# Graph attention: value copies and finishes moved between ScalarE, VectorE and GpSimd

**Profile.** One profiled execution on the slowest core, in us unless ns is written; L12 is line 12 of the kernel. 1 busy time (PEld: TensorE's weight loads), 2 busy tenths in 40 slices (PEclk: granted clock), 3 DMA queues, 4 the chain that ended last, 5 costly groups with the idle time before them and its releaser, 6 DMA issues.

```text
span 363.8 us, 7663 instructions; the slowest of 8 cores (360.8 to 363.8 us)
## 1 busy us (share of the span) xinstructions
PE 353.0 (97%) x2816; PEld 311.1 (86%) x2816; DVE 295.9 (81%) x975; ACT 163.0 (45%) x365; POOL 119.3 (33%) x202
## 2 busy tenths in 40 slices
PE   5999999999999999999999999999999999999994
PEld 4998899899899899899689789789789789878883
DVE  4779899899978868899968699799689997546785
ACT  2333535234343134135446621524431737967892
POOL 3100690593390482591492000000000118101122
PEclk9899999999999999999999999999999999999998
DMA  7999850200200300220011003200000000000111
GB/s 154 218 235 247 243 191 4 65 0 2 66 2 2 128 2 1 67 65 2 2 21 46 0 1 117 80 2 0 2 0 0 3 0 2 1 2 26 47 48 67
DMA packets 9620, 19.62 MB, mean 54 GB/s; under 512 B 1648, under 2 KB 6640, under 8 KB 9456
## 3 DMA queue, kind: packets, MB, share of 16 engines
q1 hardware_dynamic: 9584, 19.14, 19.1%
HBM read 17.57 MB, written 1.57 MB: 53 GB/s over the span
## 4 chain that ended last, share of the span: by engine, by line
PE 95%; DMA 2%; DVE 1%; ACT 1%; issue 1%; SPq 0%; DVEq 0%
PE bank L119 23%; PE bank L121 22%; PE bank L120 22%; PE bank L361 5%; PE bank L436 4%; PE bank L437 4%; PE bank L557 3%; PE bank L638 3%; PE bank L405 3%; PE bank L624 2%; PE bank L646 2%; DMA features<-in_x 2%; PE bank L427 1%; PE bank L420 1%; PE bank L548 0%
## 5 line engine op out<-in xcount | busy, mean ns | idle before, releaser
L119 PE MATMUL bank<-weights_high,hT 128*128 128x384 f32 x285 | 99.9, 350 | 0.0
L121 PE MATMUL bank<-weights_high,hT 128*128 128x384 f32 x285 | 95.8, 336 | 0.0
L120 PE MATMUL bank<-weights_low,hT 128*128 128x384 f32 x285 | 95.5, 335 | 0.0
L119 PEld LDWEIGHTS bank<-weights_high,hT 128*128 128x128 f32 x285 | 53.6, 188 | 1.0
L120 PEld LDWEIGHTS bank<-weights_low,hT 128*128 128x128 f32 x285 | 53.7, 188 | 0.9
L121 PEld LDWEIGHTS bank<-weights_high,hT 128*128 128x128 f32 x285 | 53.5, 188 | 0.0
L964 DVE TENSOR_TENSOR proj<-bank,directed_bias 128x384 f32<-128x384 f32 x72 | 38.6, 550 | 8.3 <-PE bank L121 8.1
L119 PE MATMUL bank<-hT,weights_high 128*128 128x512 f32 x108 | 44.2, 409 | 0.1
L121 PE MATMUL bank<-hT,weights_low 128*128 128x512 f32 x108 | 42.1, 390 | 0.0
L120 PE MATMUL bank<-hT,weights_high 128*128 128x512 f32 x108 | 42.1, 389 | 0.0
L739 ACT ACTIVATE h<-h,shift,rstd 128x384 f32<-128x384 f32 x24 | 17.0, 706 | 46.0 <-POOL shift L1383 46.0
(11 more groups left out here) (130 smaller groups left out, 721.3 us busy)
## 6 DMA issues: line engine op xcount, KB each, us to landing
raw_weights<-in_weights SPq DMA_DIRECT2D x17, 576.0 KB, 5.1
out<-features SPq DMA_DIRECT2D x8, 192.0 KB, 1.9
directed_bias<-in_directed_bias SPq DMA_DIRECT2D x1, 1152.0 KB, 18.2
features<-in_x SPq DMA_DIRECT2D x4, 192.0 KB, 4.4
features<-in_x SPq DMA_DIRECT2D x1, 768.0 KB, 13.3
raw_weights<-in_weights SPq DMA_DIRECT2D x3, 192.0 KB, 6.4
directed_bias<-in_directed_bias SPq DMA_DIRECT2D x3, 192.0 KB, 12.5
directed_gamma<-in_directed_gamma SPq DMA_DIRECT2D x1, 576.0 KB, 10.1
```

Source lines behind the costliest of these rows:

```text
L119: pe.matmul(out, left[0], right[0], start=start, stop=False)
L120: pe.matmul(out, left[0], right[1], start=False, stop=False)
L121: return pe.matmul(out, left[1], right[0], start=False, stop=stop)
```

**Timings so far.**

| | us |
|---|---|
| median of 2 runs | 377.82 |
| lowest and highest run | 365.47, 390.18 |
| the profiled execution's own time | 365.52 |
| its span, slowest core | 363.8 |
| spans of the other cores | 360.8 to 363.5 |
| PE busy in the span | 353.0 (97%) |
| DVE busy | 295.9 (81%) |
| ACT busy | 163.0 (45%) |
| POOL busy | 119.3 (33%) |

**Computes.**

```python
def layernorm(x):  # over the features
    return (x - mean) / sqrt(var + 1e-5)

h = maximum(layernorm(x), 0)
x = x + directed_0(h, adj)        # softmax(h h^T / sqrt(384)) * adj, renormalised; three projections
h = maximum(layernorm(x), 0)
x = x + directed_1_2(h, adj)      # two such layers
h = maximum(layernorm(x), 0)
x = x + bilinear_3_4(h, adj)      # two bilinear layers
h = maximum(layernorm(x), 0)
# attention, 12 heads of 32 features, split_heads: (B, 12, 128, 32)
q, k, v = split_heads(h @ Wq + bq), split_heads(h @ Wk + bk), split_heads(h @ Wv + bv)
scores = einsum('bhqd,bhkd->bhqk', q, k) / sqrt(32) + beta * adj[:, None]
scores = where(adj[:, None] > 0, scores, -9e15)
probs = softmax(scores, axis=-1)
x = x + merge_heads(einsum('bhqk,bhkd->bhqd', probs, v))
```

**Modification.** Six edits. In the attention the values of the second half (four copies from PSUM to SBUF) are made by VectorE and counted by a semaphore of their own, and the last value product stands behind unit 13 in place of unit 12. Each finish of a graph stands in VectorE's even unit, behind the score copies that follow the burst's unit, in place of the odd one. Of the last graph's two additions, the first is on GpSimd. In the opening VectorE normalises the second graph and takes the first transposed state before the statistics of the third graph, and the normalisation of the third graph and its transposes come later. TensorE's first score product of the second graph stands ahead of the transposes.

```diff
--- before.py
+++ after.py
@@ -66,7 +66,7 @@
 FILLS_BEFORE = [(n, f"{what}{g}") for g in range(GROUP) for n, what in ((0, "V"), (1, "T"))]
 FILLS_AHEAD = {2: [(1, "M2")]}
 FILLS_AFTER = {0: [(1, "M0")], 1: [(1, "M1")], 2: [(1, "M3")], 3: [(1, "M4")], 4: [(1, "M5")],
-               6: [(1, "V0")], 8: [(1, "V1")], 10: [(1, "V2")], 12: [(1, "V3")]}
+               6: [(1, "V0")], 8: [(1, "V1")], 10: [(1, "V2")], 13: [(1, "V3")]}
 RINGS = [FIRST_FILLS[bank::2] for bank in range(2)]
 RINGS += [[(0, "V1"), (0, "V3")], [(0, "V2")]]
 CONTEXT_BANKS = (2, 3)
@@ -246,8 +246,9 @@
         minus_edge_ready = sem("minus_edge_ready")
         q_bias_ready, ones_ready, masked_part_done, edge_bias_ready, bias_added = (
             sem("q_bias_ready"), sem("ones_ready"), sem("masked_part_done"), sem("edge_bias_ready"), sem("bias_added"))
-        qk_in_psum, qk_ready, head_value_in_psum, head_value_ready = (
-            sem("qk_in_psum"), sem("qk_ready"), sem("head_value_in_psum"), sem("head_value_ready"))
+        qk_in_psum, qk_ready, head_value_in_psum, head_value_ready, late_value_ready = (
+            sem("qk_in_psum"), sem("qk_ready"), sem("head_value_in_psum"), sem("head_value_ready"),
+            sem("late_value_ready"))
         heads_in_psum, heads_ready, head_exp_done = sem("heads_in_psum"), sem("heads_ready"), sem("head_exp_done")
         pT_in_psum, pT_ready_act, pT_ready_dve = sem("pT_in_psum"), sem("pT_ready_act"), sem("pT_ready_dve")
         out_in_psum, inv_sum_done, head_out_ready, y_ready, last_y_ready, last_in_psum = (
@@ -293,7 +294,11 @@
                 return qk_ready, n * MIXES + g + 1
             if what[0] == "T":
                 return hT_ready, nth(FIRST_A + n, g)
-            return {"V": head_value_ready, "O": head_out_ready}[what[0]], nth(n, g)
+            return value_taken(n, g) if what[0] == "V" else (head_out_ready, nth(n, g))
+
+        def value_taken(n, g):
+
+            return (late_value_ready, g + 1) if n else (head_value_ready, g + 1)
 
         @block.sync
         def _(sp):
@@ -342,10 +347,9 @@
                 load_weights(layer)
             for n in range(HALVES):
                 for g in range(GROUP):
+                    sp.wait_ge(y_ready, nth(n, g))
                     if (n, g) == LAST_GRAPH:
-                        sp.wait_ge(last_y_ready, SETS)
-                    else:
-                        sp.wait_ge(y_ready, nth(n, g))
+                        sp.wait_ge(last_y_ready, 1)
                     sp.dma_start(graphs_of(out, graph(n, g), 1), features[:, graph(n, g):graph(n, g) + 1, :])\
                       .then_inc(out_stored, 16)
             sp.wait_ge(out_stored, 16 * GRAPHS)
@@ -375,8 +379,9 @@
                     for part in (0, 1):
                         pe.matmul(into, hT_of(0, c, 0)[part], w[0][:, c, :], start=(c == 0 and part == 0), stop=False)
                     if c == 0:
+                        high_score(0, 1)
+                    if c == 1:
                         transpose_h(0, 2)
-                        high_score(0, 1)
                 for c in range(CHUNKS):
                     pe.wait_ge(*((first_low_done[c], 1) if c < CHUNKS - 1 else (split_done, 1)))
                     last = pe.matmul(into, hT_of(0, c, 0)[0], w[1][:, c, :], start=False, stop=(c == CHUNKS - 1))
@@ -650,7 +655,7 @@
             def outputs(graph_nth):
 
                 n, g = graph_nth // GROUP, graph_nth % GROUP
-                pe.wait_ge(head_value_ready, nth(n, g))
+                pe.wait_ge(*value_taken(n, g))
                 ring_free(n, f"O{g}")
                 pe.wait_ge(pT_ready_act, (graph_nth + 1) * SETS)
                 pe.wait_ge(pT_ready_dve, (graph_nth + 1) * SETS)
@@ -870,8 +875,9 @@
                     take_probsT(v)
                     if v + SETS < UNITS:
                         head_exponent(v + SETS)
-                    for item in FILLS_AFTER.get(v, ()):
-                        take(*item)
+                    for n, what in FILLS_AFTER.get(v, ()):
+                        if what[0] != "V":
+                            take(n, what)
 
             def take_first_high(c):
                 at = first_chunk(c)
@@ -1273,6 +1279,11 @@
                 dve.tensor_copy(probsT[:, g % 2, tiles[-1], :, :],
                                 probsT_bank[1][:, 0:ROWS * NODES].rearrange("p (k n) -> p k n", k=ROWS)).then_inc(pT_ready_dve, 1)
 
+            def take_late_value(n, g):
+                dve.wait_ge(head_value_in_psum, nth(n, g))
+                dve.tensor_copy(head_value[:, n, g, :, 0:HEAD],
+                                ring_of(n, f"V{g}")[:, 0:FEATS].rearrange("p (k n) -> p k n", k=HEADS)).then_inc(late_value_ready, 1)
+
             def finish(n, g):
 
                 wide = ring_of(n, f"O{g}")[:, 0:HEADS * WIDE].rearrange("p (k n) -> p k n", k=HEADS)
@@ -1298,9 +1309,10 @@
                     dve.wait_ge(inv_sum_done, nth(n, g) + part)
                     dve.tensor_tensor(normed, wide[:, :, :, 0:HEAD], sums.unsqueeze(3).to_broadcast([P, ROWS, TILES, HEAD]), ALU.mult)\
                        .then_inc(head_out_ready, 1)
-                    dve.wait_ge(bias_added, nth(n, g))
-                    dve.wait_ge(head_out_ready, nth(n, g) + part)
-                    dve.tensor_tensor(at, normed, at, ALU.add).then_inc(last_y_ready, 1)
+                    if part:
+                        dve.wait_ge(bias_added, nth(n, g))
+                        dve.wait_ge(head_out_ready, nth(n, g) + part)
+                        dve.tensor_tensor(at, normed, at, ALU.add).then_inc(last_y_ready, 1)
 
             def attention():
                 residual(FIRST_A - 1, 0)
@@ -1318,10 +1330,13 @@
                 for v in range(UNITS):
                     if v % SETS == 0 and v + SETS < UNITS:
                         take_head_scores(v + SETS)
+                    for n, what in FILLS_AFTER.get(v - 1, ()):
+                        if what[0] == "V":
+                            take_late_value(n, int(what[1]))
                     take_probsT(v)
                     if v % SETS == 0 and v + SETS < UNITS:
                         take_head_scores(v + SETS + 1)
-                    if v % SETS and v > SETS:
+                    if v % SETS == 0 and v:
                         finish((v // SETS - 1) // GROUP, (v // SETS - 1) % GROUP)
                 finish_last()
 
@@ -1331,13 +1346,13 @@
             first_stats(1)
             first_norm(0)
             first_var(1)
+            first_norm(1)
+            take_hT_low(0, 0)
             first_stats(2)
             first_var(2)
-            first_norm(1)
-            take_hT_low(0, 0)
-            first_norm(2)
             split_first_low(0)
             take_hT_low(0, 1)
+            first_norm(2)
             split_first_low(1)
             split_first_low(2)
             first_stats(3)
@@ -1446,11 +1461,12 @@
                 add_bias(1)
                 for n in range(HALVES):
                     for g in range(GROUP):
-                        if (n, g) != LAST_GRAPH:
-                            at = features[:, graph(n, g), :]
-                            pool.wait_ge(bias_added, nth(n, g))
-                            pool.wait_ge(head_out_ready, nth(n, g))
-                            pool.tensor_tensor(at, h[:, n, g, :], at, ALU.add).then_inc(y_ready, 1)
+                        at, normed = features[:, graph(n, g), :], h[:, n, g, :]
+                        if (n, g) == LAST_GRAPH:
+                            at, normed = (row.rearrange("p (c j n) -> p c j n", c=ROWS, j=ROW_TILES)[:, :, 0:TILES, :] for row in (at, normed))
+                        pool.wait_ge(bias_added, nth(n, g))
+                        pool.wait_ge(head_out_ready, nth(n, g))
+                        pool.tensor_tensor(at, normed, at, ALU.add).then_inc(y_ready, 1)
 
             pool.memset(ident[:, :], 0.0).then_inc(built, 1)
             pool.memset(minus_half[:, :], -0.5).then_inc(built, 1)
```

**Forecast.** The prediction took TensorE to bound nearly everything, busy 353.0 of the 363.8 us span. Opening 0.6 us plus end 1.7 us gave 2.3 us off 365.5 us: 363.2 us, range 361.3 to 365.4 us.

**Effect.** The kernel needs nearly the same time, 0.25% less.

| | before | changed |
|---|---|---|
| median, us | 365.33 (42 runs) | 364.13 (43 runs) |
| lowest, us | 364.07 | 363.25 |
| ratio to before, 95% interval | | 0.9975 (0.9966 to 0.9983) |
| span, slowest core, us | 363.8 | 363.0 |
| spans of the cores, us | 360.8 to 363.8 | 360.4 to 363.0 |

The time fell by 0.25%, 0.0025 x 365.3 = 0.9 us (the two medians are 1.2 us apart). The 364.13 us lie in the forecast range, but the forecast gain was 2.3 us, more than twice the measured one. Some executions, one of the two behind the 377.82 us that stood before the change among them, are disturbed and some per cent longer, so the ratios, and the times given for the experiments, are of undisturbed executions alone.

A forecast was written before the change was run, and what follows sets the result against it.

The forecast's parts named there:

- TensorE bounds nearly everything, so moved copies are worth only what it waits for: Whole kernel: TensorE busy 353.0 of 363.8 us; moved copies gain only TensorE's waits plus what stands behind its last matmul.
- The last full burst starts 0.6 us sooner: End: last value product one unit later, its copy on VectorE; last full output burst starts about 0.6 us sooner.
- Finish 0.7 us and first addition 0.75 us off VectorE's last chain: End: seventh graph's finish moves under the last transposes, about 0.7 us; first half's addition goes to GpSimd, 0.75 us.
- the whole end term: End: 0.6 + 0.7 + 0.75 = 2.05 us; 0.6 to 0.8 us if TensorE's 1.30 us pause stays; 1.7 us taken.
- The opening keeps 0.6 us: the second graph's transposes 1.5 us sooner, the first product 1.2 us: Opening: second graph normalised first, transposes from 8.91 to about 7.4 us, first product 1.2 us earlier; 0.6 us kept.
- VectorE becomes what TensorE waits for, 0.6 us in each pair of units: Attention: extra copies and earlier finishes make TensorE wait for VectorE in seven later pairs, 4.2 us, ending at 367.4 us.

**Why the prediction was wrong in size.**

**Main cause.** The forecast was a gain of 2.3 us, and 0.9 us was measured. The loss is at the end of the kernel. TensorE's last ten output matmul records belong to a new 256-instruction block of its program, and in the changed kernel they wait 1.2 to 2.1 us for that block. The finish that was moved out of VectorE's last stretch and the addition that was given to GpSimd shorten a chain that runs beside this wait. With both undone and all else of the change kept, the kernel was not slower (0.9959 of the time before, interval 0.9944 to 0.9974, against 0.9967, 0.9954 to 0.9979, for the full change). When 24 dummy instructions were taken out of the opening, so that the block boundary fell behind the last matmul, the pause vanished and the changed kernel took 362.2 us, 0.9928 of the time before (0.9907 to 0.9949).

**"TensorE bounds nearly everything, so moved copies are worth only what it waits for."** Right. Four more copies on VectorE and four fewer on ScalarE cost nothing. Busy time went from 295.9 to 297.7 us on VectorE, and on all eight cores the only waits of TensorE listed behind 300 us are pauses that no engine ended.

**"The last full burst starts 0.6 us sooner."** Right. The bursts of the sixth and seventh graph start 4.29 us apart instead of 4.88 us, 0.59 us less. This comes from the value copies on VectorE and the later last value product, since it is also there with the finishes put back (4.19 us) and not with the opening alone changed (4.89 us). It is the part of the end that arrived.

**"Finish 0.7 us and first addition 0.75 us off VectorE's last chain."** Right as lengths, and wrong as a gain. The prediction saw the pause of 1.30 us, said that only 0.6 to 0.8 us counts if it stays, and then took 1.7 us, between that and the 2.05 us of the case without it. That is the step that failed: it counted 1.1 of the 1.45 us of finish and addition although nothing in the change could move the pause. Of this 1.45 us nothing arrived. The row of the last ten matmuls showed them ending at 360.44 us, and VectorE came free at about the same time, 360.5 us. Two chains of one length had to be read as a maximum and not as a mean. Without the pause the whole end term was there. From the start of the last burst to VectorE's last result it is 3.71 us on all eight cores of the kernel before, and 2.25 us on all eight of the changed kernel, both with 24 instructions fewer: 1.46 us, against 1.45 forecast. With the pause the changed kernel has 3.62 to 4.53 us there and the kernel before 3.71 to 3.78 us. The times agree. The changed kernel and the kernel before, both with 24 instructions fewer, are 0.67% apart, 2.4 us; less the 0.4 us of the opening that is 2.0 us, against 2.05 us in the sum. With the pause, 0.9 - 0.4 = 0.5 us.

**"The opening keeps 0.6 us: the second graph's transposes 1.5 us sooner, the first product 1.2 us."** The size fits, perhaps by luck: the mechanism is not shown. The opening alone measured 0.9988 of the time before (0.9978 to 0.9999), 0.4 us on the slowest core, but the mean span of the eight cores did not fall (361.9 us against 361.7 us). The forecast read the 8.91 us of one core. On the five cores of that execution that kept TensorE's full clock the transposes started at 7.65 to 8.34 us and the first three-part product at 11.2 to 11.9 us; with the opening alone changed all eight are at 11.4 to 12.2 us. The other three, with the clock at 0.50 for 3.4 us, were at 13.4 to 13.7 us. So the new order gained against these three and lost a little against the five. Such a fall of the clock is too rare to be the usual source of the 0.4 us (9 of the 288 core spans of the kernel before that were taken beside these runs have a mean granted clock under 0.9945, as these three do); what makes the slowest core faster stays open. The reason given for what is lost again, ScalarE's late conversion of the third weight matrix, holds on some cores only. On the slowest core of the changed kernel both large conversions run back to back from 15.68 us, and what takes the gain back is the load of the last chunk of the first matrix (TensorE waits 0.81 us for its conversion) and the second graph's low part (0.68 us).

**"VectorE becomes what TensorE waits for, 0.6 us in each pair of units" (the way to no gain).** This did not happen. No wait of TensorE for VectorE is listed behind 300 us on any core.

**What to carry to other kernels.**

A pause of TensorE that the profile puts down to nothing, and that stands at the same instruction in every core, is part of the critical path like any wait. Before summing what other engines save behind it, check whether the pause ends after their chain does, and take the longer of the two. Where short instructions crowd at the very end of a program, look for its pauses inside such a crowd and count on from one of them in steps of 256. (Counting from the first record would miss: here 5,819 is 187 more than a multiple of 256.) If the last boundary falls a few instructions before the end, a few instructions fewer anywhere ahead of it can be worth more than the change itself; here 24 dummy ones were worth 0.4 to 0.5% of 365 us, 1.4 to 1.7 us (0.9928 of the time before against 0.9967 and 0.9975), once VectorE's chain had been shortened, and nothing measurable before that (0.9995, 0.9982 to 1.0008).

**What the runs showed of the hardware.**

The pauses inside TensorE's bursts of small matmuls stand after 4,795, 5,051 and 5,819 records, and after 5,051, 5,307 and 5,563 records in the kernels with 24 instructions fewer, always multiples of 256 apart, and the last one goes with a 16 KB packet of the instruction queue. In the changed kernel the last packet began at 356.6 us, took 1.34 us, and TensorE went on 1.3 us after its end, at 359.25 us; in the kernel before it began at 357.7 us, took 0.88 us, and TensorE went on at 360.13 us, 1.5 us after its end. A burst of output matmuls runs 192 records in 1.03 us, while from the start of the packet to TensorE's going on it is 2.4 and 2.6 us. This fits bursts that use up their instructions faster than the next block comes, and long products that do not: on the slowest core no wait of TensorE is listed between 13 and 300 us. The pause also swings: 1.16 to 2.07 us over the eight cores of one execution. Finally, the same addition of 128 x 192 elements took VectorE 0.75 us where GpSimd was adding at the same time (with the opening alone changed, VectorE from 358.22 to 358.97 us and GpSimd from 357.76 to 358.76 us) and 0.36 us where it was not. That is an association in these traces and was not tried by itself.
